# Four norms: a square root and a reciprocal for each unit, in place of Ln and Exp over all units

**Profiler page.** How to read it: one execution, slowest core, us unless ns; L and a number is a source line. 1 busy time by engine, 2 the same in 40 slices (tenths; PEclk the granted TensorE clock), 3 DMA queues, 4 the chain that set the end, 5 groups by cost and what they waited for, 6 DMA issues and landing times.

```text
span 2154.8 us, 22401 instructions
## 1 busy us (share of the span) xinstructions
PE 1646.6 (76%) x6418; PEld 1087.1 (50%) x6419; DVE 1030.2 (48%) x1962; ACT 695.4 (32%) x1208; POOL 328.1 (15%) x384
## 2 busy tenths in 40 slices
PE   5877548999995877757787767499559965775894
PEld 2555445766772545333344334266537752364782
DVE  3233352222224555328998996554453343345552
ACT  2233322333333454323334342232313223022441
POOL 0000002222211000000000000165024410003660
PEclk8877559999996899967888888699579987876997
DMA  8000051110002000300000002322611130202223
GB/s 279 1 0 0 0 195 32 35 34 34 30 24 81 0 0 1 117 0 1 0 0 0 0 0 108 109 88 76 238 35 64 64 107 9 44 3 87 88 82 127
DMA packets 82021, 118.25 MB, mean 55 GB/s; under 512 B 21613, under 2 KB 69422, under 8 KB 80814
## 3 DMA queue, kind: packets, MB, share of 16 engines
q1 hardware_dynamic: 64654, 73.84, 10.2%
q0 software_dynamic: 15744, 43.01, 6.1%
q10 hardware_dynamic: 1568, 0.71, 0.1%
HBM read 82.89 MB, written 34.64 MB: 55 GB/s over the span
## 4 chain that ended last, share of the span: by engine, by line
PE 60%; DVE 20%; ACT 7%; DVEq 4%; issue 4%; DMA 3%; SPq 1%; ACTq 1%; POOL 0%; POOLq 0%
PE PS L842 13%; PE PS L863 11%; DVE W L2107 6%; PE PS L851 4%; PE PS L463 3%; DVE W L2101 3%; PE PS L838 3%; PE PS L203 2%; PE PS L504 2%; PE PS L792 2%; PE PS L1300 2%; DVEq L2105 2%; PE PS L861 2%; PE PS L824 2%; DMA W<-rows_y 2%
## 5 line engine op out<-in xcount | busy, mean ns | idle before, releaser
L755 POOL DMA_INDIRECT S<-rows_x,SOURCE x164 | 158.9, 969 | 1325.7 <-DVE SOURCE L1028 1257.8
L842 PE MATMUL PS<-W,S 128*128 x624 | 294.0, 604 | 6.4 <-DVE S L1033 3.6
L863 PE MATMUL PS<-W,S 128*128 x1092 | 255.0, 380 | 0.5 <-DVE S L1058 0.4
L1033 DVE COPY S<-PS 128x256 f32<-128x256 f32 x164 | 69.6, 424 | 316.4 <-PE PS L824 316.4
L759 POOL DMA_INDIRECT rows_y<-S,TARGET x164 | 161.2, 983 | 379.9 <-DVE S L1056 226.8
L863 PEld LDWEIGHTS PS<-W,S 128*128 128x128 f32 x1092 | 198.6, 190 | 23.3 <-issue 1.1
L842 PEld LDWEIGHTS PS<-W,S 128*128 128x128 f32 x624 | 119.8, 193 | 110.7 <-issue 105.2
L1987 PE MATMUL PS<-W,WS 128*128 128x512 f32 x256 | 150.4, 742 | 8.7 <-DVE W L2111 8.7
L1136 ACT ACTIVATE S<-PS 128x512 f32<-128x512 f32 (+1 forms) x125 | 66.3, 530 | 280.6 <-PE PS L842 197.1
L2107 DVE TENSOR_TENSOR_SCAN W<-W 128x2048 f32<-128x2048 f32 x32 | 141.6, 4424 | 2.4
L1132 ACT ACTIVATE S<-PS,WS 128x128 f32<-128x128 f32 x312 | 84.7, 382 | 86.3 <-PE PS L851 86.0
(11 more groups left out here) (416 smaller groups left out, 2524.2 us busy)
## 6 DMA issues: line engine op xcount, KB each, us to landing
W<-in_w SPq DMA_DIRECT2D x2, 8192.0 KB, 25.5
W<-rows_y SPq DMA_DIRECT2D x32, 512.0 KB, 7.4
W<-in_w SPq DMA_DIRECT2D x4, 4096.0 KB, 12.9
rows_x<-S SPq DMA_DIRECT2D x16, 512.0 KB, 6.6
W<-in_w SPq DMA_DIRECT2D x2, 2048.0 KB, 19.2
S<-rows_x,SOURCE POOLq DMA_INDIRECT x164, 2.7
rows_y<-S,TARGET POOLq DMA_INDIRECT x164, 2.4
gram<-W SPq DMA_DIRECT2D x16, 162.0 KB, 2.0
```

Source lines behind the costliest of these rows:

```text
L755: pool.indirect_dma_start(xc[j % DEPTH], None, k.dram["rows_x"], bass.IndirectOffsetOnAxis(k.SOURCE[:, j:j + 1], 0)).then_inc(xc_loaded[j ...
L842: mm = nc.tensor.matmul(up_bank(s)[:, b * 512:(b + 1) * 512], xct[:, ct, :], w1[:, ct, bass.ds(e, 1), b * 512:(b + 1) * 512], start=ct == ...
L863: mm = nc.tensor.matmul(out[:, 0:CH], ht[s][:, f, :], w2[:, bass.ds(e, 1), f, :], start=f == 0, stop=f == inner - 1)
```

**Old kernel.**

| what | value |
|---|---|
| median of 3 runs | 2147.58 us (2144.42 to 2150.37) |
| the profiled execution | 2156.62 us, span 2154.8 us |
| busy share | PE 76%, DVE 48%, ACT 32%, POOL 15% |
| layer 0: first mean matmul, scaling starts, ends | 12.22, 36.46, 41.07 us |
| layer 2: the same | 670.35, 693.28, 697.89 us |
| layer 3: the same | 896.08, 919.06, 923.67 us |
| layer 6: the same | 1776.61, 1799.59, 1804.20 us |
| VectorE idle just before the scaling, layers 0, 2, 3, 6 | 6.58, 3.62, 8.35, 8.35 us |

**Reference program.**

```python
def _ln_c(v, eps=1e-06):            # over the 256 channels
    m = jnp.mean(v, axis=1, keepdims=True)
    s = jnp.var(v, axis=1, keepdims=True)
    return (v - m) / jnp.sqrt(s + eps)
...
x = x + _L0_conv_ref(_ln_c(x), ...)      # layer 0
t = t + _L0_ffn_ref(_ln_t(t), ...)       # layer 1, experts
x = x + _L1_conv_ref(_ln_c(x), ...)      # layer 2, scan over heads
t = t + _L1_ffn_ref(_ln_t(t), ...)       # layer 3, scan over channels
x = x + _L2_conv_ref(_ln_c(x), ...)      # layer 4, experts
t = t + _L2_ffn_ref(_ln_t(t), ...)       # layer 5, experts
x = x + _L3_conv_ref(_ln_c(x), ...)      # layer 6, correlation
t = t + _L3_ffn_ref(_ln_t(t), ...)       # layer 7, experts
```

**Modification.** Each unit gets a square root on ScalarE as soon as its variance is there and ScalarE comes to it, and then on VectorE a reciprocal, a drain and the multiply. In layers 3 and 6 VectorE scales unit 0 between the centring of unit 2 and that of unit 3; in layers 0 and 2 all scaling comes after the other work. The root of unit u - 2 is put ahead of the squares of unit u. The rest of the diff renames the semaphore `rstd_ready` to `root_done`.

```diff
@@ -214,30 +214,46 @@
 
     def norm_vector(self, dve, layer, between=None):
         V = self.nc.vector
-        for u in range(UNITS):
+
+        def centre(u):
             units = slice(u * UNIT, (u + 1) * UNIT)
             dve.wait_ge(self.mean_ready, self.norm_nth(layer, u))
             V.tensor_tensor(self.XN[:, :, units], self.X[:, :, units], spread(self.bank(u), 1, CT), ALU.subtract).then_inc(self.centred, 1)
+
+        def scale(u):
+            xn = self.XN[:, :, u * UNIT:(u + 1) * UNIT]
+            root = self.bank(UNITS + u)
+            dve.wait_ge(self.root_done, self.norm_nth(layer, u))
+            V.reciprocal(root, root)
+            dve.drain()
+            V.tensor_tensor(xn, xn, spread(root, 1, CT), ALU.mult).then_inc(self.xn_ready, 1)
+
+        for u in range(UNITS):
+            centre(u)
+            if u == UNITS - 2 and not between:
+                scale(0)
         if between:
             between(dve)
-        dve.wait_ge(self.rstd_ready, self.norms.index(layer) + 1)
-        for u in range(UNITS):
-            xn = self.XN[:, :, u * UNIT:(u + 1) * UNIT]
-            V.tensor_tensor(xn, xn, spread(self.bank(UNITS + u), 1, CT), ALU.mult).then_inc(self.xn_ready, 1)
-
-    def norm_scalar(self, act, layer, eps):
+            scale(0)
+        for u in range(1, UNITS):
+            scale(u)
+
+    def norm_scalar(self, act, layer, eps, last=True):
         A = self.nc.scalar.activation
+
+        def root(u):
+            act.wait_ge(self.var_ready, self.norm_nth(layer, u))
+            A(self.bank(UNITS + u), self.bank(UNITS + u), ACT.Sqrt, bias=eps).then_inc(self.root_done, 1)
+
         for u in range(UNITS):
             act.wait_ge(self.centred, self.norm_nth(layer, u))
             if u >= 2:
-                act.wait_ge(self.var_ready, self.norm_nth(layer, u - 2))
+                root(u - 2)
             A(self.SQ[u % 2], self.XN[:, :, u * UNIT:(u + 1) * UNIT], ACT.Square).then_inc(self.squared, 1)
-        act.wait_ge(self.var_ready, self.norm_nth(layer, UNITS - 1))
-        var = self.PS[:, UNITS:2 * UNITS, :]
-        A(var, var, ACT.Ln, bias=eps)
-        act.drain()
-        A(var, var, ACT.Exp, scale=-0.5).then_inc(self.rstd_ready, 1)
-        act.wait_ge(self.xn_ready, self.norm_nth(layer, UNITS - 1))
+        root(UNITS - 2)
+        root(UNITS - 1)
+        if last:
+            act.wait_ge(self.xn_ready, self.norm_nth(layer, UNITS - 1))
 
     def take_unit(self, act, layer, u):
```

More of the change, by code:

```diff
@@ L167, in __init__ @@
         self.w1_loaded, self.l2c_loaded, self.l2f_loaded, self.l3_loaded = (sem(n) for n in ("w1_loaded", "l2c_loaded", "l2f_loaded", "l3_loaded"))
-        self.mean_ready, self.centred, self.squared, self.var_ready, self.rstd_ready, self.xn_ready, self.xu_ready, self.unit_done = (
-            sem(n) for n in ("mean_ready", "centred", "squared", "var_ready", "rstd_ready", "xn_ready", "xu_ready", "unit_done"))
+        self.mean_ready, self.centred, self.squared, self.var_ready, self.root_done, self.xn_ready, self.xu_ready, self.unit_done = (
+            sem(n) for n in ("mean_ready", "centred", "squared", "var_ready", "root_done", "xn_ready", "xu_ready", "unit_done"))
         self.tiles_ready = sem("tiles_ready")
```

**Outcome.** Change in run time: +1.3%.

The changed kernel takes 2173.45 us (median of 6 runs, 2171.75 to 2187.29); the kernel before, run beside it, 2147.51 us (6 runs, 2144.42 to 2159.85). The ratio is 1.013, with a 95% interval of 1.010 to 1.016: slower by 26 us.

A forecast was written before the change was run, and what follows sets the result against it. The prediction put all four norms on the path, with VectorE setting the pace through its reciprocals. Layer terms of +7.4, +4.8, +6.1 and +6.1, perhaps +0.6, gave +25 us, 2172 us; less overlaps 2171 us, range 2160 to 2181.

The forecast's parts named there:

- The outcome: Whole kernel: slower, 2171 us; chances faster 0.06, within 0.3% 0.06, slower 0.88.
- The reciprocal's size: VectorE, each unit: 6.2 ns a column, about 3.3 us for 512 columns, some 4.65 us with multiply and drain.
- The rival: Reciprocal at about a tensor_scalar's pace, near 0.7 us: norms save 3 to 5 us each, about 2131 us; faster 0.06.
- Layer 0: First layer's norm: taps end at 29.9, four units end at 48.5 against 41.1, +7.4 us.
- Layer 2: Scan over heads: find_scores ends at 689.7, fourth unit at 708.3, VectorE before idled until 703.2; +4.8 us.
- VectorE's next step: Layer 2, after the norm: taken at the fourth unit's end, 708.3, against 703.2 before; +4.8 us.
- busy throughout: Layer 2: VectorE, after idling until 703.2 for the next step in the kernel before, is then always busy; +4.8 us.
- Layers 3 and 6: Norms of the scan over channels and the correlation: scaling ends at 929.8 against 923.7 in the scan; +6.1 us each.
- The Exp load after layer 3's norm: Scan over channels: an Exp table load now missing after the norm, perhaps +0.6 us.
- The sum: All four norms together: +25 us, 2172 us, a little taken off for overlaps to give 2171 us.

The follow-up runs named there:

- first pair of profiled executions: One profiled execution each of the changed kernel and the kernel before, without further edits: 2173.63 and 2156.62 us.
- second pair: Both kernels profiled once more with no edit, on another chip: 2169.79 us for the kernel before, 2180.96 us for the changed one.
- the seven profiled executions: Two each of the kernel before and the changed kernel, one each with the plain pass, without the split and with three reciprocals.

**Why the prediction was right.**

**The outcome.** It said 2171 us, range 2160 to 2181, slower; measured were 2173.45 us and a ratio of 1.013 to the kernel before. The main cause is the reciprocal on VectorE: 16 of them, 3361 ns each, 53.8 us in all, end to end with the multiplies on the path that ends each norm. They outweigh what they replace, waits of VectorE for Ln and Exp of 3.6 to 8.4 us a norm, against 13.4 us of reciprocals. With a plain pass of the same shape in the reciprocal's place and all else of the change kept, the kernel took 2133.7 us, 13 us below the kernel before; with three reciprocals in place of one it took 2278.78 us, 105 us above the changed kernel for 110 us of added reciprocals.

**The reciprocal's size.** The prediction took 6.2 ns a column from two small reciprocals, of 4 and 16 columns, and said 3.3 us for 512 and 4.65 us for a unit with its multiply. Measured: 3.36 and 4.57 us; a kernel that takes one reciprocal of 2048 columns for all four units needs 12966 ns for it, so the slope from 512 columns is (12966 - 3361) / 1536 = 6.25 ns. The rival, that it runs at the pace of a tensor_scalar (694 ns for the same 512 columns), fell, and its time, 2131 us, is what the kernel with the plain pass took within 3 us. The Trainium skill, in "VectorE: DVE Perf Modes", section "First, the fixed hardware budget", says that the reciprocal is a hardware iterative divide with a repeat count of 8. Read as eight steps for each value, which is an estimate from the page, it would take up to 8 times a plain pass; the trace agrees with the direction and shows 4.8 times at this width, 3361 against 694 ns, both with their fixed part.

**Layer 0**, +7.4 us said, +7.0 measured: VectorE goes without a gap from the taps to the last multiply, as said; the unit was 0.08 us too long.

**Layer 2**, +4.8 us said, +3.8 measured in the first pair of profiled executions and +0.8 in the second, where the kernel before took 228.6 us for the layer and not 225.7. TensorE gets the first unit no later (24.1 us after the layer's start, 24.2 before), and that does not help, as said. Two steps were off, and their errors went opposite ways. The prediction let VectorE's next step start when the fourth unit was scaled; it starts 1.4 us after that, once ScalarE has made an activation, so it is 6.3 us later than before and not 5.1 (708.3 less 703.2, which the prediction wrote as 4.8). And that VectorE is busy throughout after it was too strong: 66 us into the layer the delay is down to 3.7 us, because VectorE waits there for TensorE, 7.09 us in the kernel before and 4.90 us in the changed one.

**Layers 3 and 6**, +6.1 us each said, +4.7 each measured. This is the step that missed most. The prediction let the root of unit 0 wait for its table load after unit 2 was centred. The load ran 2.9 us before that, in the time in which ScalarE waited, and the root began at once, 11.2 us after layer 3's start and not 12.5. The Exp load after layer 3's norm was put at perhaps 0.6 us; it is there, at its full 1.28 us.

**The sum.** By the first pair of profiled executions the change is worth 20.2 + 1.3 = 21.5 us, against 25 us said; with layer 2 as in the second pair it is 3 us less. The rest of the measured 26 us are stretches whose code is the same. In both executions of the changed kernel layer 4 takes 203.6 and 203.9 us against 201.0 and 201.1 in both of before, and layer 6 after its norm 88.8 and 88.6 against 86.9 and 87.0. The granted clock is lower there: in the first pair 81.4 us of layer 4 are at 1.2 GHz against 75.0, and 34.2 us of layer 6's stretch against 28.9. The windows of layer 4 (the granted clock is the number before the last two), before and after:

```profile
1330.82:1531.82 201.00, 151.79 (x637) 102.50 (x637) 101.16 (x315) 59.21 (x98) 76.24 (x78) 0.81 0.37 124
```

```profile
1337.85:1541.48 203.63, 154.55 (x636) 103.88 (x637) 101.47 (x315) 59.21 (x98) 76.24 (x78) 0.80 0.37 123
```

Why the clock was lower isn't shown. The longer norm alone doesn't do it: with each reciprocal done three times, and TensorE idle for 30.9 us ahead of it, layer 6 after its norm took 87.6 us and layer 4 201.6; with the plain pass, and TensorE idle for 4.1 us, layer 6 after its norm took 89.1 us. So it was partly luck that the total came out nearly as said: what the prediction put too high in the norms was matched by terms that it did not have.

**The profiled pair against the medians.** The 17 us between the profiled executions are these terms less 11.3 us by which layer 0 after its norm happened to be longer in that execution of before, whose 2156.62 us lie 9 us above its median. That the runs without a profile differ in the same place is only argued, from their granted clocks: over the whole span it was 0.834 in the profiled execution of before, and 0.837 to 0.842 in seven others of the same kernel, which took 2141 to 2148 us.

**What to carry to other kernels.**

Before moving an inversion from ScalarE to VectorE, price the reciprocal by its columns: here 6.25 ns each, and 4.8 times a plain pass at 512 columns. By these figures it pays only on small tiles or where VectorE has that time free, which no run here tried. Splitting a step by unit and changing its arithmetic are two changes, to be tried apart: with the square root and the reciprocal done over all four units at once the kernel took 2195.2 us, 22 us more than with the split, and both are slower than Ln and Exp. A stage of a few microseconds is best judged by its own length in the trace, since the same kernel's untouched stages can differ by 8 us between executions.

**What the runs showed of the hardware that was not expected.**

- ScalarE ran a table load 2.9 us before the activation that needed it, while that engine was waiting for a semaphore (904.52 against 907.46), so a load that stands ahead of a wait can cost nothing. In layer 0 the same load is at 22.30 and its activation at 25.23.
- The Ln (L237) and the Exp (L239) of the kernel before needed a table load each, 4 and 4 in the four norms, 1283 ns every time. The Trainium skill, in "ScalarE: Activation LUTs", section "Table sets: the hidden batching unit", says that Ln and then Exp need one load, as one set holds both; the measurement decides, and here each had its own:

```profile
L237 ACT ACT_TABLE_LOAD x4 | 5.1, 1283 | 0.1
L239 ACT ACT_TABLE_LOAD x4 | 5.1, 1283 | 0.2
```

- 32 matmuls of 128x32 took 6.88 us or 4.11 us, in executions of two kernels that have the same code there. The Trainium skill, in "TensorE: Matmul & The Clock Gate", section "Part 1: The HAM clock gate (the "warmup" mystery)", gives two levels, 1.2 and 2.4 GHz; the trace agrees, as every clock record of the seven profiled executions is at one of the two, and shares such as 0.78 and 0.86 are means over stretches with both. Layer 0 after its norm took from 218 to 237 us, with 98 to 138 us of it at 1.2 GHz; its length less half of that time is 167 to 169 us in all seven.
